# Moving the normalisation of layer-norm rows from GpSimd to VectorE

**Profile.** The page is one execution under the profiler, slowest core; times in us unless marked ns, Lnnn a source line. Parts: engine busy times, 40 slices in busy tenths (PEclk is TensorE's granted clock), DMA queues, the critical chain, the costliest instruction groups (busy, mean ns, idle before and its releaser), DMA issues.

```text
span 202.6 us, 6629 instructions; the slowest of 8 cores (200.0 to 202.6 us)
## 1 busy us (share of the span) xinstructions
PE 185.0 (91%) x2804; PEld 149.7 (74%) x2804; DVE 135.6 (67%) x275; ACT 126.1 (62%) x230; POOL 67.1 (33%) x114
## 2 busy tenths in 40 slices
PE   6958989999999998999999899999997989884995
PEld 6945767877777786777877688877775868773995
DVE  1370878988774897877759978884897992550162
ACT  2376598877774689776666786765676665431340
POOL 1219229065444065444400835200039100017500
PEclk9999999999999999999999999999997999997599
DMA  6996240300000000000000000000000000000101
GB/s 78 243 289 167 83 169 0 108 5 3 2 3 3 0 3 3 0 3 5 3 0 3 2 3 3 3 0 3 0 5 3 0 3 3 0 0 26 29 2 52
DMA packets 3821, 6.65 MB, mean 33 GB/s; under 512 B 944, under 2 KB 2352, under 8 KB 3792
## 3 DMA queue, kind: packets, MB, share of 16 engines
q1 hardware_dynamic: 3504, 6.23, 11.5%
q10 hardware_dynamic: 288, 0.00, 0.1%
HBM read 5.71 MB, written 0.52 MB: 31 GB/s over the span
## 4 chain that ended last, share of the span: by engine, by line
PE 64%; DVE 13%; ACT 7%; DMA 5%; issue 5%; POOL 4%; SPq 1%; ACTq 0%; DVEq 0%; POOLq 0%
PE proj_ps L549 11%; PE proj_ps L550 8%; PE proj_ps L551 8%; PE scores_ps L607 8%; PE heads_ps L634 6%; DMA wv_raw<-in_wv 5%; PE turn_ps L621 5%; PE sum_ps L549 4%; PE sum_ps L551 3%; PE heads_ps L688 3%; PE sum_ps L550 3%; POOL z L255 3%; DVE row_max L465 3%; DVE probs L468 2%; ACT probsT L359 2%
## 5 line engine op out<-in xcount | busy, mean ns | idle before, releaser
L465 DVE TENSOR_REDUCE row_max<-scores_ps 128x8 f32<-128x512 f32 x32 | 22.1, 689 | 21.6 <-PE scores_ps L607 21.6
L370 ACT ACTIVATE heads_hi<-heads_ps 128x512 fp32r<-128x512 f32 x32 | 19.1, 597 | 23.2 <-PE heads_ps L634 23.2
L474 DVE TENSOR_REDUCE row_sum<-probs 128x8 f32<-128x512 f32 x32 | 21.9, 683 | 11.0 <-ACT probs L364 10.3
L247 POOL TENSOR_TENSOR var_eps<-mean_var,eps_sb 128x4 f32<-128x4 f32 x6 | 1.2, 202 | 78.3 <-DVE mean_var L445 78.3
L607 PEld LDWEIGHTS scores_ps<-keys,queries 64*64 64x64 f32 x1024 | 18.2, 137 | 11.1 <-issue 6.5
L607 PE MATMUL scores_ps<-keys,queries 64*64 64x64 f32 x1024 | 22.7, 227 | 0.7 <-ACT queries L354 0.7
L478 DVE TENSOR_TENSOR probs<-probs,row_inv 128x512 f32<-128x512 f32 x32 | 22.2, 695 | 1.1
L468 DVE TENSOR_TENSOR probs<-scores_ps,row_max 128x512 f32<-128x512 f32 x32 | 22.1, 692 | 1.1
L354 ACT ACTIVATE keys<-proj_ps 128x512 f32<-128x512 f32 x32 | 18.9, 593 | 6.1 <-PE proj_ps L551 5.9
L364 ACT ACTIVATE probs<-probs 128x512 f32<-128x512 f32 x32 | 20.0, 625 | 3.4 <-DVE probs L468 3.4
L485 DVE TENSOR_TENSOR heads_lo<-heads_ps,heads_hi 128x512 fp32r<-128x512 f32 x32 | 21.8, 681 | 0.3 <-ACT heads_hi L370 0.2
(11 more groups left out here) (111 smaller groups left out, 391.6 us busy)
## 6 DMA issues: line engine op xcount, KB each, us to landing
wq_raw<-in_wq SPq DMA_DIRECT2D x2, 512.0 KB, 7.6
wo_raw<-in_wo SPq DMA_DIRECT2D x2, 512.0 KB, 8.2
wk_raw<-in_wk SPq DMA_DIRECT2D x1, 512.0 KB, 6.7
wv_raw<-in_wv SPq DMA_DIRECT2D x1, 512.0 KB, 9.7
wp_raw<-in_wp SPq DMA_DIRECT2D x1, 512.0 KB, 5.5
out_y<-xs SPq DMA_DIRECT2D x8, 64.0 KB, 1.5
c_raw<-in_ctxT SPq DMA_DIRECT2D x1, 384.0 KB, 11.5
wk_raw<-in_wk SPq DMA_DIRECT2D x1, 384.0 KB, 8.5
```

The source lines that it names most:

```text
L465: dve.tensor_reduce(top, sc, AX_X, ALU.max).then_inc(max_done, 1)
L474: dve.tensor_reduce(row_sum[:, s % 2, :], e, AX_X, ALU.add).then_inc(norm_sum_done, 1)
```

**Starting point.**

| what | value |
|---|---|
| median of 3 runs | 203.86 us (203.68 to 205.98) |
| the profiled execution's own time | 204.36 us |
| its span (slowest core) | 202.6 us |
| PE (TensorE matmul) busy | 185.0 us, 91% |
| DVE (VectorE) busy | 135.6 us, 67% |
| ACT (ScalarE) busy | 126.1 us, 62% |
| POOL (GpSimd) busy | 67.1 us, 33% |
| chain that ended last, by engine | PE 64%, DVE 13%, ACT 7%, DMA 5%, issue 5%, POOL 4% |
| z on POOL in that chain | 3% of the span |
| z on POOL in all | 20 instructions, 15.7 us |

**Task.**

```python
def _ln(x, g, b):
    mu = jnp.mean(x, axis=-1, keepdims=True)
    var = jnp.mean(jnp.square(x - mu), axis=-1, keepdims=True)
    return (x - mu) * jax.lax.rsqrt(var + EPS) * g + b
...
h = _ln(x, g1, be1)
x = _attn(h, h, Wq1, Wk1, Wv1, Wo1, bo1) + x
h = _ln(x, g2, be2)
x = _attn(h, context, Wq2, Wk2, Wv2, Wo2, bo2) + x
h = _ln(x, g3, be3)
y = h @ Wp + bp
a, gate = (y[..., :FF_HID], y[..., FF_HID:])
x = a * jax.nn.gelu(gate, approximate=False) @ W2 + b2 + x
```

**Change tried.** z of norms 2, 3, 4 and 5 is computed by VectorE instead of GpSimd: for norms 2 to 4 right after `normalise` of steps 11, 19 and 27, for norm 5 after `gate_up(1, 1)`. GpSimd still computes rstd, and still z of norm 1; VectorE already had z of norm 0. VectorE's `ln_z` now waits until the transpose of the norm before has read the z buffer, and reads the tiles of the group that k names.

```diff
@@ GpSimd
                 if s in LN_TURN_AT and s > 1:
                     k = LN_TURN_AT[s]
                     ln_rstd(k)
-                    ln_z(k)
                     if k == LNS - GROUPS:
                         add_bias(0)
...
             ln_rstd(LNS - 1)
-            ln_z(LNS - 1)
             h_low_part(LNS - 1)
             add_bias(1)
@@ VectorE
             def ln_z(k):
                 dve.wait_ge(rstd_done, k + 1)
+                wait(dve, ln_turned, k)
                 for i in range(GPAIRS):
-                    dve.tensor_scalar(z[:, i, :], xs[:, i, :], mean_var[:, i, 0:1], rstd[:, i:i + 1], ALU.subtract,
+                    dve.tensor_scalar(z[:, i, :], xs[:, k % 2 * GPAIRS + i, :], mean_var[:, i, 0:1], rstd[:, i:i + 1], ALU.subtract,
                                       ALU.mult).then_inc(z_done, 1)
...
                 if s - 1 in SUM_TURN_AT:
                     ln_stats(SUM_TURN_AT[s - 1] + 2)
                 normalise(s)
+                if s - 1 in SUM_TURN_AT:
+                    ln_z(SUM_TURN_AT[s - 1] + 2)
...
             add_residual(ALL_GROUPS - 1)
             ln_stats(LNS - 1)
             gate_up(1, 1)
+            ln_z(LNS - 1)
             for p in range(PAIRS // 2):
                 y_out(p)
```

**Predicted.** The prediction took TensorE to set the pace in the attention steps, and z to be on the path at the end. It summed +2.9 - 2.0 - 0.2 = +0.7 us to 204.6 us, range 202.2 to 206.2 us.

**Effect.** Change in run time: +0.79%.

The kernel with the change takes 205.96 us (median of 20 runs) against 204.23 us before (20 runs). The ratio is 1.0079 with a 95% interval of [1.0054, 1.0105]: 1.6 us slower. The ratio is taken over the fast runs alone and so leaves out one run of 219.59 us, in which the cores of one die had a granted clock of 0.81 to 0.86. The prediction was 204.6 us, with a range of 202.2 to 206.2 us.

A forecast was written before the change was run, and what follows sets the result against it.

The forecast's parts named there:

- The other way that it named: Whole kernel: step delays partly taken back by the later layer norm, clock stays up at the end, 202.0 us; no separate chance.
- z on GpSimd was not on the path in the steps, but for a little at norm 4: Attention steps: GpSimd's 3.14 us z ends about when needed, so removing it gives nothing; in the last step probably late, 0.5 us.
- Each of the three norms in the steps delays the kernel by about 1.15 us, the last one by 0.5 us less: Attention steps, norms 2 to 4: VectorE's z pushes row_max, exponential, probsT copy and transpose by about 1.15 us each; +2.9 us total.
- The end gains 2.0 us: At norm 5: TensorE waits through GpSimd's 3.14 us z; VectorE is free and ends z 2.0 us earlier, -2.0 us.
- The term for the clock: At the end, transposes and what follows run at a fallen clock; shorter idle may keep part of it, -0.2 us.

**Why the prediction was right, and which of its terms were not.**

The forecast was 204.6 us, a small loss of 0.7 us; the kernel took 205.96 us, 1.6 us over the kernel before (ratio 1.0079, interval 1.0054 to 1.0105). Direction and range held; the size did not, as the interval says 1.1 to 2.1 us. Of the 1.4 us between 204.6 and 205.96 us, 0.4 us is the kernel before, which took 204.23 us over 20 runs and 203.86 us in the three that the forecast started from. The sum behind it was +2.9 us in the attention steps, where z of norms 2 to 4 is computed, -2.0 us at the end, where z of norm 5 is, and -0.2 us for the clock. The other way that it named, a time of 202.0 us, lies below its own range of 202.2 to 206.2 us.

**The main cause of the outcome** is where z stands in VectorE's order in the steps. It was put ahead of row_max of the next step, which is the head of a chain of subtraction, exponential, copy of the turned probabilities, and TensorE's next transpose. TensorE waits for that copy and not for z: its wait before the transpose of z grew from 0.67 to 1.69 us. With the same z on VectorE, but behind the subtraction of the next step, the wait is 0.67 us again and the kernel takes 201.05 us, 1.5% less than before (ratio 0.9851, interval 0.9785 to 0.9917). The change so contains a loss and a gain: with z of norms 2 to 4 alone on VectorE the kernel takes 207.76 us (ratio 1.0178), with norm 5 alone 201.62 us (ratio 0.9877).

**z on GpSimd was not on the path in the steps, but for a little at norm 4.** Right. TensorE's wait before the transpose named ScalarE's copy and not GpSimd. At norm 4 the four transposes of z took 0.95 us and take 0.66 us now, so GpSimd's z had held them up by 0.3 us.

**Each of the three norms in the steps delays the kernel by about 1.15 us, the last one by 0.5 us less.** Right in kind: 1.02 us for norms 2 and 3 (38.6 to 39.6 us between norms). VectorE's four instructions take 1.11 us as forecast, from 340 ns each with overlapping starts. For norm 4 the delay left after the clock is taken out is 0.7 us: 31.65 us from norm 4 to norm 5 when TensorE's waits are filled with products that nobody reads, against 30.9 to 31.0 us before on cores with full clock. The wait grew by 1.03 us and the 0.3 us of late z went away. So the sum of the delays is 2.7 us, forecast 2.9 us. With z behind the subtraction 0.2 to 0.3 us of it are left, all at norm 4.

**The end gains 2.0 us.** Mis-sized. The way from the statistics of norm 5 to the first gate product became 2.3 us shorter (9.39 to 7.07 us on the core looked at), and 1.0 us more came behind that product, because the clock stayed up. The forecast read this gate product as the next one after the wait, but the transposes and 16 products of weights stand between. These show the clock, with 2.02 us instead of 3.62 us, and the 1.0 us itself comes from the gate products behind them, which follow each other faster (the second starts 0.46 us after the first, and not 0.79 us). With norm 5 alone on VectorE, norm 5 to the end took 18.8 to 19.4 us instead of 21.2 to 22.2 us. The term for the clock was -0.2 us and measured -1.0 us on that core. The clock fell at norm 5 on all eight profiled cores before and on three with the change, and the slowest core is one of the three.

**The step that was missing** is the clock in the steps. The prediction asked what a shorter wait gives back at the end and did not ask what a longer wait costs in the middle. With TensorE's wait at 1.69 us, the granted clock fell behind norm 3 on four of eight profiled cores (to 0.53 from 118 to 125 us on the slowest core), and they lose 1.5 to 3.1 us there; with 0.67 us none did. Behind norm 4, where the wait grew from 1.12 to 2.14 us, it fell on three cores before and on all eight with the change. When the waits were filled with seven products of the identity each, with z where the change puts it and the chain on VectorE and ScalarE as late as with the change, the clock stayed at 1.00 on all eight cores from 112 to 166 us and the kernel took 204.43 us, no different from the kernel before beside it (ratio 0.9986, interval 0.9955 to 1.0018). So the fallen clock behind norms 3 and 4 is worth about 1.9 us of the kernel with the change (1.0 to 2.7 us by the intervals), and less against the kernel before, where it fell on three cores too; how much less no run shows. The measured time is the slowest core's, so a fall on some of the cores is enough. The forecast of the delays came out near. That the total did too is luck and not insight: the larger gain at the end (-3.3 us on a core whose clock stayed up there, forecast -2.2 us) and the unforeseen falls in the steps nearly cancelled.

The Trainium skill, page "TensorE: Matmul & The Clock Gate", section "What's actually happening", says that activity releases a throttle which is the default state. The trace agrees: products without any use gave full clock back on all eight cores. By that rule the change had to be read for the idle time it adds on TensorE, and the prediction did so at one place only.

Of the engines, the Trainium skill's page "GPSIMD Engine Reference", section "Engine selection", calls GpSimd about two times slower than VectorE for elementwise operations with two inputs and puts it at roughly line rate with one. Here z has one tensor and two scalars per row, and takes 797 ns on GpSimd and 340 ns on VectorE, 2.3 times; the measurement decides. That gain was real, and in the steps it bought nothing but the 0.3 us at norm 4.

**What to carry to other kernels.**

An operation moved to a faster engine must go where that engine would otherwise wait, not merely where its inputs are ready: here the same 1.1 us cost 1.0 us ahead of row_max, and behind the subtraction, beside the exponential, nothing at norms 2 and 3 and 0.2 to 0.3 us at norm 4. Read the releaser of the wait: it named the copy of the probabilities and not z, so a faster z could bring next to nothing there, while at the end it named z, and z of norm 5 alone on VectorE made the kernel 2.5 us faster. Where TensorE is the bound, add up the idle time that a change gives it in each stage, since a longer wait can cost a lower clock behind it. On the slowest of eight cores that was 3.1 us here, for a wait that grew by 1.0 us.

**What the runs showed of the hardware.**

The step from a wait of 0.67 us to one of 1.69 us was enough for the granted clock to fall on some cores behind norm 3 and not on others, under the same program. Cores on which it fell, of the eight of one profiled execution each:

| kernel | wait at norm 3, cores | wait at norm 4, cores |
|---|---|---|
| before | 0.67 us, 0 | 1.12 us, 3 |
| z of norm 5 alone on VectorE | 0.67 us, 0 | 1.12 us, 2 |
| z behind the subtraction | 0.67 us, 0 | 1.12 us, 0 |
| the change | 1.69 us, 4 | 2.14 us, 8 |
| z of norms 2 to 4 alone on VectorE | 1.69 us, 1 | 2.14 us, 7 |
| the change, seven products in the wait | filled, 0 | 0.57 us left, 0 |

Behind norm 2 the wait of 1.69 us was followed by no fall on any of 16 cores (the change, and norms 2 to 4 alone). So the length of the last wait alone doesn't decide it, and what else sets which core falls was not tried. Behind norm 3 a core that fell lost 1.5 us, or 3.1 us where the fall lasted about twice as long.

Seven products of the identity show as 14 records of 128x128 and take 1.73 us; 12 show as 24 and take 2.84 us. Filling must be measured: the longer one lengthened norm 2 to 3 and norm 3 to 4 by 0.8 us each, and with it the kernel took as long as with the change alone (ratio 1.0065 against 1.0079), though the clock stayed up.
